# Weight rows dealt in neighbouring twos, and the second pair's inputs loaded ahead of the value weights, in a two-layer graph kernel

**Profile.** How to read it: one execution, slowest core, us unless ns; L and a number is a source line. 1 busy time by engine, 2 the same in 40 slices (tenths; PEclk the granted TensorE clock), 3 DMA queues, 4 the chain that set the end, 5 groups by cost and what they waited for, 6 DMA issues and landing times.

```text
span 102.4 us, 1931 instructions; the slowest of 8 cores (100.0 to 102.4 us)
## 1 busy us (share of the span) xinstructions
PE 93.4 (91%) x530; PEld 78.1 (76%) x530; DVE 70.0 (68%) x271; ACT 62.1 (61%) x144; POOL 34.4 (34%) x65
## 2 busy tenths in 40 slices
PE   3994999999999999999999999999999989999840
PEld 3782989887889697898788989977778678887320
DVE  0702789769986884879782976468999673917790
ACT  5145377789969867695649777633953716366100
POOL 3123179758319304090012045005332700050400
PEclk9999999999999999999999999999999999999999
DMA  2469998860000000002000000000022002220014
GB/s 71 125 123 225 333 265 193 261 210 0 3 0 0 0 0 6 0 0 102 0 3 0 0 10 0 0 0 0 10 95 90 13 6 102 106 102 0 0 51 154
DMA packets 5666, 6.81 MB, mean 67 GB/s; under 512 B 789, under 2 KB 3862, under 8 KB 5656
## 3 DMA queue, kind: packets, MB, share of 16 engines
q1 hardware_dynamic: 5656, 6.69, 22.0%
HBM read 4.60 MB, written 2.10 MB: 65 GB/s over the span
## 4 chain that ended last, share of the span: by engine, by line
PE 74%; DMA 7%; DVE 7%; issue 3%; ACT 3%; SPq 2%; DVEq 1%; ACTq 0%
PE h_bank L920 8%; PE h_bank L923 7%; PE h_bank L921 7%; DMA adjts<-adjt_dram 7%; PE turn_bank L929 6%; PE part_bank L1057 5%; PE qkv_bank L994 5%; PE part_bank L1063 5%; PE part_bank L920 5%; PE qkv_bank L1001 4%; PE qkv_bank L995 4%; PE part_bank L923 4%; PE part_bank L921 4%; PE qkv_bank L1011 4%; PE h_bank L1084 2%
## 5 line engine op out<-in xcount | busy, mean ns | idle before, releaser
L472 ACT ACTIVATE h<-h_bank,rstd 128x512 f32<-128x512 f32 x16 | 11.0, 690 | 15.7 <-PE h_bank L923 15.5
L281 POOL TENSOR_TENSOR h<-h,const_all 128x512 f32<-128x512 f32 x8 | 10.3, 1291 | 21.4 <-ACT h L472 21.4
L920 PE MATMUL h_bank<-w_hi,h_hi 128*128 128x512 f32 x32 | 14.2, 443 | 0.3 <-DVE h_lo L706 0.3
L921 PE MATMUL h_bank<-w_lo,h_hi 128*128 128x512 f32 x32 | 12.6, 395 | 0.0
L929 PE MATMUL turn_bank<-ident,xn 128*128 128x128 f32 x64 | 10.4, 285 | 0.2 <-DVE xn L616 0.2
L994 PE MATMUL qkv_bank<-w_hi,h_hi 128*128 128x384 f32 x28 | 10.1, 359 | 0.2 <-ACT h_hi L406 0.2
L1063 PE MATMUL part_bank<-u,alpha 128*128 128x256 f32 x32 | 9.7, 401 | 0.6 <-DVE u L730 0.6
L737 DVE SCALAR_TENSOR_TENSOR hb<-part_bank,rinv,h 128x256 f32<-128x256 f32 x16 | 7.5, 478 | 3.8 <-PE part_bank L1063 3.6
L923 PE MATMUL h_bank<-w_hi,h_lo 128*128 128x512 f32 x32 | 10.0, 394 | 0.0
L1057 PE MATMUL part_bank<-p2s,alpha 128*128 128x257 f32 x32 | 9.8, 392 | 0.2 <-DVE hb L737 0.2
L995 PE MATMUL qkv_bank<-w_lo,h_hi 128*128 128x384 f32 x28 | 9.5, 338 | 0.0
(11 more groups left out here) (94 smaller groups left out, 215.2 us busy)
## 6 DMA issues: line engine op xcount, KB each, us to landing
xs<-x_dram SPq DMA_DIRECT2D x7, 256.0 KB, 7.5
out_dram<-xs SPq DMA_DIRECT2D x7, 256.0 KB, 2.0
adjts<-adjt_dram SPq DMA_DIRECT2D x8, 128.0 KB, 6.1
w_f<-w_wk_dram SPq DMA_DIRECT2D x3, 256.0 KB, 5.2
xs<-x_dram SPq DMA_DIRECT2D x2, 128.0 KB, 2.2
w_f<-wv_t_dram SPq DMA_DIRECT2D x1, 256.0 KB, 5.4
wvt_f<-w1v_t_dram SPq DMA_DIRECT2D x1, 256.0 KB, 7.0
out_dram<-xs SPq DMA_DIRECT2D x2, 128.0 KB, 1.8
```

Source lines behind the costliest of these rows:

```text
L281: pool.tensor_tensor(out=h01[:, p % R3, :, 0:D], in0=h01[:, p % R3, :, 0:D], in1=const_all[:, 0:D].unsqueeze(1).broadcast_to([P, G, D]), o ...
L472: act.activation(h01[:, p % R3, g], h01_bank[:, g], ACT.Copy, scale=rstd1[:, p, g:g + 1]).then_inc(h01_saved[g], 1)
L920: nc.tensor.matmul(out_, h_hi[:, c, g], w_hi_[:, c], start=c == 0, stop=False)
L921: nc.tensor.matmul(out_, h_hi[:, c, g], w_lo_[:, c], start=False, stop=False)
```

**Timings so far.**

| what | value |
|---|---|
| median of 3 runs | 104.21 us (103.88 to 107.14) |
| the profiled execution's own time | 104.21 us |
| its span, slowest of 8 cores | 102.4 us (100.0 to 102.4) |
| PE busy | 93.4 us, 91% of the span |
| DVE busy | 70.0 us, 68% |
| ACT busy | 62.1 us, 61% |
| POOL busy | 34.4 us, 34% |
| layer 1's centring, line 428, on ACT | 7.2 us in 16 instructions, 501 ns each |
| PE's share of the chain that ended last | 74% |
| DMA `adjts<-adjt_dram` in that chain | 7% |
| DMA packets, under 2 KB | 5666, 3862 |

**Task.**

```python
def _L0_gnn_ref(x, adj_matrix, W_qk, W_v):
    q, k = jnp.split(jnp.einsum('bnd,ed->bne', x, W_qk), 2, axis=-1)      # ATT_DIM 64
    v = jnp.einsum('bnd,ed->bne', x, W_v)
    scores = jnp.einsum('bnd,bmd->bnm', q, k) * inv_scale
    w = jax.nn.softmax(jnp.sum(scores * adj_matrix, axis=-1, keepdims=True), axis=1)
    return w * v

def _L1_gnn_ref(X, A, Wv, bv, aw, ab, Wk, bk):
    Xw = X @ Wv + bv
    sj, si = Xw @ aw[:d, 0], Xw @ aw[d:, 0]
    e = jax.nn.leaky_relu(sj[:, None, :] + si[:, :, None] + ab[0], negative_slope=0.2)
    alpha_matrix = A * jnp.exp(e)
    transition = alpha_matrix / (jnp.sum(alpha_matrix, axis=-1, keepdims=True) + 1e-12)
    H, Xk = 0, X
    for k in range(3):
        H = H + Xk @ Wk[k] + bk[k]
        Xk = jnp.einsum('bij,bjd->bid', transition, Xk)
    return jax.nn.relu(H)

h = jnp.maximum(_layernorm(x, axis=-1), 0.0); x = x + _L0_gnn_ref(h, adj, ...)
h = jnp.maximum(_layernorm(x, axis=-1), 0.0); x = x + _L1_gnn_ref(h, adj, ...)
# x: (128, 128, 256) float32, adj: (128, 128, 128)
```

**Change tried.** Three things change together. First, every weight's 256 rows go to partitions as `(p c)` where they went as `(c p)`: partition p takes rows 2p and 2p + 1, which lie side by side in memory, and the centrings write their output features in the same order, with a stride of two elements on the side that is read. Second, the two graphs of pair 1 are loaded each by itself, ahead of the value weights, and pair 1's layer 0 is normed, turned and split graph by graph in the manner of pair 0, on DVE and with both turn banks; pair 0's adjacency is multiplied ahead of its value product. Third, layer 1's centring of every pair moves from ACT to DVE, and the lists of all engines are written in a new order (the new list has 13 warm-up multiplications of the identity, the old one 18).

```diff
-            wk_v = w1_wk.rearrange("k (c p) e -> k p c e", p=P)
+            wk_v = w1_wk.rearrange("k (p c) e -> k p c e", c=C)
...
-                sp.dma_start(w0_f[:, :, E2:QKV], wv_t.rearrange("(c p) e -> p c e", p=P)).then_inc(wv_in, 16)
+                sp.dma_start(w0_f[:, :, E2:QKV], wv_t.rearrange("(p c) e -> p c e", c=C)).then_inc(wv_in, 16)
...
             load_first_x(0)
             load_first_x(1)
-            load_w0()
+            load_wqk()
             load_adjt(0)
-            load_x(1)
+            load_second_x(0)
+            load_second_x(1)
+            load_wv()
             load_x(2)
+            load_adjt(1)
             load_w2()
             load_fold()
-            load_adjt(1)
             load_x(3)
             load_biases()
             load_w01()
...
+        wvt_by_c = wvt_f[:, :, :].rearrange("p k (q c) -> p k c q", c=C)
+        def by_chunk(t):
+            return t.rearrange("n (c q) -> n q c", c=C)
+        def as_stored(t):
+            return t.rearrange("n (q c) -> n q c", c=C)
...
-                    last = act.activation(xn0[:, p % R2, g], xs[:, p, g], ACT.Relu, bias=nm0[:, p, g:g + 1])
+                    last = act.activation(by_chunk(xn0[:, p % R2, g]), as_stored(xs[:, p, g]), ACT.Relu, bias=nm0[:, p, g:g + 1])
...
+            def split_second_h0(g):
+                act.wait_ge(second_turned[g], 1)
+                act.activation(h0_hi[:, 1, :, g], first_turn_h[g][:, :, g], ACT.Copy).then_inc(second_hi[g], 1)
...
-            def center1(p):
-                if p >= R2:
-                    act.wait_ge(tr1_done, p - R2 + 1)
-                act.wait_ge(nm1_ready, p + 1)
-                for g in range(G):
-                    last = act.activation(xn1[:, p % R2, g], xs[:, p, g], ACT.Relu, bias=nm1[:, p, g:g + 1])
-                last.then_inc(xn1_ready, 1)
...
+            def second_norm(g):
+                dve.wait_ge(x_second[g], 16)
+                dve.bn_stats(out=stats0[:, 1, g], in_=xs[:, 1, g]).then_inc(second_stats[g], 1)
...
+                dve.tensor_scalar(out=by_chunk(xn0[:, 1, g]), in0=as_stored(xs[:, 1, g]), scalar1=mv0[:, 1, g, 0:1], scalar2=0.0,
+                                  op0=ALU.subtract, op1=ALU.max).then_inc(second_xn[g], 1)
+            def split_second_h0(g):
+                dve.wait_ge(second_hi[g], 1)
+                dve.tensor_tensor(out=h0_lo[:, 1, :, g], in0=first_turn_h[g][:, :, g],
+                                  in1=h0_hi[:, 1, :, g].bitcast(F32), op=ALU.subtract).then_inc(second_lo[g], 1)
...
-            def negate_mean1(p):
+            def center1(p):
+                if p >= R2:
+                    dve.wait_ge(tr1_done, p - R2 + 1)
                 dve.wait_ge(mv1_ready, p + 1)
-                dve.tensor_scalar(out=nm1[:, p], in0=mv1[:, p, :, 0], scalar1=-1.0, scalar2=None,
-                                  op0=ALU.mult).then_inc(nm1_ready, 1)
+                for g in range(G):
+                    last = dve.tensor_scalar(out=by_chunk(xn1[:, p % R2, g]), in0=as_stored(xs[:, p, g]), scalar1=mv1[:, p, g, 0:1],
+                                             scalar2=0.0, op0=ALU.subtract, op1=ALU.max)
+                last.then_inc(xn1_ready, 1)
...
+            def second_turn(g, **free):
+                (turn0_free, turn1_free)[g](**free)
+                pe.wait_ge(second_xn[g], 1)
+                turn(first_turn_h[g], xn0[:, 1], (g,)).then_inc(second_turned[g], 1)
...
             first_qk(0)
             first_qk(1)
-            warm_up(1)
+            adjacency_k(0, 0)
+            adjacency_k(0, 1)
+            warm_up(2)
+            second_turn(0, first=1)
+            warm_up(4)
+            scores_to_rows(0, second=1)
+            warm_up(2)
             first_v(0)
-            adjacency_k(0, 1)
-            adjacency_k(0, 0)
+            second_turn(1, first=1)
             first_v(1)
-            scores_to_rows(0, first=1)
-            warm_up(8)
             softmax_to_columns(0)
-            warm_up(4)
-            transpose_xn0(1, x1=1)
-            fold_logit_weights(first=1)
+            qkv_hi(1, 0)
+            qkv_lo(1, 0)
             qkv_hi(1, 1)
-            qkv_hi(1, 0)
-            transpose_xn1(0, fold=1)
-            qkv_lo(1, 1)
-            qkv_lo(1, 0)
-            transpose_xn0(2, h0=1)
...
```

More of the change, by code:

```diff
@@ L115, in build @@
         x_first = sem_g("x_first")
-        x_in = [None] + [sem(f"x_in{p}") for p in range(1, PAIRS)]
+        x_second = sem_g("x_second")
+        x_in = [None, None] + [sem(f"x_in{p}") for p in range(2, PAIRS)]
         adjt_in = [sem(f"adjt_in{p}") for p in range(PAIRS)]
@@ L393, in center0 @@
                     act.wait_ge(first_turned, G)
-                if p > R2:
-                    act.wait_ge(tr0_done, p - R2)
-                act.wait_ge(nm0_ready, p)
+                if p == R2 + 1:
+                    for g in range(G):
+                        act.wait_ge(second_turned[g], 1)
+                if p > R2 + 1:
+                    act.wait_ge(tr0_done, p - R2 - 1)
+                act.wait_ge(nm0_ready, p - 1)
                 for g in range(G):
-                    last = act.activation(xn0[:, p % R2, g], xs[:, p, g], ACT.Relu, bias=nm0[:, p, g:g + 1])
+                    last = act.activation(by_chunk(xn0[:, p % R2, g]), as_stored(xs[:, p, g]), ACT.Relu, bias=nm0[:, p, g:g + 1])
                 last.then_inc(xn0_ready, 1)
+            def split_second_h0(g):
+                act.wait_ge(second_turned[g], 1)
+                act.activation(h0_hi[:, 1, :, g], first_turn_h[g][:, :, g], ACT.Copy).then_inc(second_hi[g], 1)
             def split_h0(p):
-                act.wait_ge(tr0_done, p)
+                act.wait_ge(tr0_done, p - 1)
                 if p > R2:
@@ L493, in _ @@
             split_h0(2)
+            save_qkv(1, 1)
+            center0(3)
             split_w01()
[L495 to L500, removed]
+            split_h0(3)
+            split_h1(0)
+            split_logit_weights()
             save_qkv(2, 0)
             save_qkv(2, 1)
-            leaky_logits(0)
+            save_constants()
+            softmax_exp(1)
+            save_p2(0, 0)
@@ L534, in _ @@
+            split_h0(5)
+            split_h1(2)
             save_qkv(5, 1)
             softmax_exp(4)
+            save_qkv(5, 0)
+            split_h1(3)
+            save_h01(2, 0)
+            save_p2(2, 0)
             save_h01(2, 1)
+            split_h0(6)
+            save_p2(2, 1)
+            split_h0(7)
+            leaky_logits(2)
+            edge_exp(2)
+            save_h01(3, 0)
+            save_qkv(6, 1)
+            softmax_exp(5)
+            save_qkv(6, 0)
+            save_p2(3, 1)
@@ L537, in _ @@
+            split_h1(4)
+            save_qkv(7, 0)
+            save_qkv(7, 1)
+            softmax_exp(6)
+            save_h01(4, 0)
+            save_p2(4, 1)
+            split_h1(5)
+            softmax_exp(7)
             save_h01(3, 1)
-            save_p2(2, 0)
-            center1(4)
-            softmax_exp(5)
             save_p2(3, 0)
[L542 to L547, removed]
@@ L565, in _ @@
-            save_p2(5, 0)
-            edge_exp(4)
-            save_h01(4, 1)
+            save_h01(5, 1)
+            leaky_logits(4)
+            edge_exp(4)
+            save_h01(5, 0)
+            split_h1(6)
+            save_p2(5, 0)
+            save_p2(5, 1)
+            split_h1(7)
+            save_p2(6, 1)
+            save_p2(6, 0)
             leaky_logits(5)
             edge_exp(5)
[L570 to L573, removed]
@@ L754, in _ @@
             first_norm(1)
+            second_norm(0)
+            scores(0)
+            split_second_h0(0)
+            second_norm(1)
+            score_bias(0)
             split_w0()
[L756 to L759, removed]
             statistics0(2)
             softmax(0)
-            negate_mean0(1)
             moments0(2)
+            split_second_h0(1)
+            negate_mean0(2)
             make_x1(0)
-            negate_mean0(2)
+            statistics0(3)
             statistics1(0)
+            moments0(3)
             moments1(0)
-            negate_mean1(0)
-            split_h0(1)
+            negate_mean0(3)
+            split_h0(2)
+            center1(0)
             fold_logit_weights()
-            statistics0(3)
+            scores(1)
             fold_constants()
-            moments0(3)
-            negate_mean0(3)
+            split_h0(3)
             split_h1(0)
-            split_h0(2)
-            scores(1)
             statistics0(4)
             score_bias(1)
+            statistics0(5)
             moments0(4)
+            statistics0(6)
             negate_mean0(4)
-            statistics0(5)
             softmax(1)
[L784 to L788, removed]
             scores(2)
             statistics0(7)
-            split_h0(3)
-            edge_weights(0)
+            moments0(5)
+            make_x1(1)
+            negate_mean0(5)
             moments0(6)
```

(194 more changed lines are left out.)

321 lines of the change are left out of this document (135 added, 186 removed).

**Outcome.** The edit cost 5.6% of the run time.

The changed kernel takes 110.16 us (median of 4 runs, 109.57 to 110.59) where the kernel before takes 104.52 us (median of 4 runs, 103.88 to 107.14). The ratio is 1.056, with a 95% interval of 1.047 to 1.064: it is slower by 5.6%.

What follows compares the result with a forecast made beforehand. TensorE was taken to bound the kernel from 14.82 us on, so only the start could be won: 104.2 - 3.0 (earlier start) + 0.5 (DVE's added work) = 101.7 us, range 99.7 to 104.0 us.

Steps and rivals of the forecast that it cites:

- The start: TensorE dense from 10.0 us, 3.0 us won: Ahead of pair 1's turn: value weights land at about 10 us, TensorE then dense, 11.8 against 14.82 us, 3.0 us off.
- The 14.82 us from which the forecast counted: Kernel before: the time pair 1 is turned, from which TensorE has hardly a gap until the tail.
- pair 0's softmax was to be done when the value weights land: Start: adjacency lands at about 7 us, so pair 0's scores and softmax are done when value weights land, about 10 us.
- The end follows the start, with TensorE dense behind it: From pair 1's turn to the tail: TensorE has hardly a gap, so the 3.0 us won ahead come off the path.
- Half a microsecond for VectorE's added work: Layer 1's centrings on DVE, 0.35 us a graph, 5.7 us in all, packed closer by the earlier start: 0.5 us given back.
- The strided centring was priced at nothing on either engine: Centrings written in the dealt feature order: the stride costs nothing on either engine.
- the larger packets help the loads: Weight loads: the larger packets of the dealt weights help a little; no size given.
- The way to the other side: DVE, loaded by centrings, holds TensorE's splits 0.7 us in each of eight pairs: 107.3 us; chance of slower 0.06.

**Why the prediction was wrong.**

The kernel was forecast at 101.7 us, 3 us faster at the start and 0.5 us given back; it took 110.16 us against 104.52 us. The main cause is that the new order lets TensorE run dry between 16 and 24 us, behind VectorE operations that are held by GpSimd's long ones and behind centrings that the new layout made slower, and that its clock then falls to half on the cores that end last. From pair 1's first split product (the first multiplication of its layer 0 by split weights) to the end every core took 85.9 to 86.2 us before; in the changed kernel it was 88.6 us where the clock stayed up and 92.4 us on the slowest core. Filling the gap with idle multiplications alone brought the ratio to the kernel before from 1.056 to 1.034; leaving out GpSimd's long operations and undoing the layout together brought it to 1.006. In the kernel before, leaving out the same GpSimd operations changed nothing (0.994, interval 0.988 to 1.001).

**The start: TensorE dense from 10.0 us, 3.0 us won.** Forecast was that the value weights land at 10.0 us and that TensorE goes on from there without a gap into pair 1. This step failed on every core. The value weights did land early, on the slowest core at 3.9 + 5.0 = 8.9 us and nowhere later than 10.2 us. But the value product began at 14.17 us there, and between 10.2 and 13.6 us on the others. It stands in TensorE's list behind eight fillers, a turn of pair 1 and the turn of the scores, and these ran before it whatever had landed. The timeline of the slowest core of the changed kernel (start us, us, engine, line):

```profile
3.89 0.55 SPq L197 DMA_DIRECT2D w_f<-wv_t_dram  x1
```

```profile
10.01 1.17 PE L1135 MATMUL h_bank<-ident 128*128 128x128 f32 x4
...
11.40 1.91 PE L1135 MATMUL h_bank<-ident 128*128 128x128 f32 x8
...
13.32 1.06 PE L1135 MATMUL h_bank<-ident 128*128 128x128 f32 x4
...
14.17 1.12 PE L1019 MATMUL part_bank<-w_f,h_f 128*128 128x256 f32 x4
```

The fillers take 4.1 us here, and 2.3 us on core 0. By the forecast's sum pair 1's first split product was to begin at 10.0 + 2.2 + 0.3 = 12.5 us; it began between 13.2 and 16.5 us over the cores, and between 14.1 and 16.4 us before. The mean over the cores went from 15.4 to 14.7 us, and the slowest core began it at 16.41 us before and at 16.45 us now. Even this comparison flatters the changed kernel by 0.95 us, as the product that folds the logit weights stood ahead of this point before and stands behind it now. The 14.82 us from which the forecast counted was the start of one late core; in the same trace another core began the same turn at 12.50 us.

Two things held the start back that the forecast put at nothing. First, pair 0's softmax was to be done when the value weights land. On the five cores with the earlier start TensorE waited 0.5 to 0.7 us for it behind the first value products (core 4 of the changed kernel):

```profile
12.84 0.84 DVE L702 TENSOR_SCALAR wprob<-wexp,wrec 2x128 f32<-2x128 f32 x1
13.74 0.22 PE L1072 MATMUL turn_bank<-ident,wprob 2*128 2x2 f32 x1 [0.54 <-DVE wprob L702]
```

This multiplication of the softmax took 0.27 us before; on seven of the eight cores it took 0.83 to 0.84 us, beside GpSimd's split of the query, key and value weights. So by these rows an earlier value product alone would not have brought the split product forward there.

Second, on cores 5, 6 and 7 the identity multiplications took about 0.24 us each until 12.5 us or later, against 0.13 us on the others from 8.6 to 9.6 us on; these are the three cores whose split product began at 15.5 to 16.5 us, and two of them ended last. Before, all eight cores were at 0.12 us by 11.6 us. In the traces with the gap filled and with rows and strides put back, too, the two slowest cores are the two with the slow multiplications. Why these cores stay slow is not settled. TensorE stood idle for 0.4 to 1.4 us between 4 and 8 us on them, and for 0.2 us at most before, but one core with 0.9 us of idle time got up to speed. No run filled those first microseconds.

**The end follows the start, with TensorE dense behind it.** This is the step that cost most. One core with an equal start shows it without any fall of the clock: core 4 began pair 1's product at 13.9 us and ended at 102.6 us, where before it began at 14.1 and ended at 100.0 us. Of these 2.8 us the folding product is 0.95 us and the idle time between 16 and 20 us 1.2 us (1.3 us, and 0.1 before). The half microsecond of idle time that is new between 32 and 40 us is made up for by as much that is gone between 40 and 80 us. The last 0.6 us is longer busy time of TensorE, which the rows don't put down to one cause. On the cores that ended last TensorE stood idle for 1.8 us between 16 and 24 us, and the gap was followed by 6 to 7 us at the granted clock 0.50, which is 3.3 us more. The forecast had no term for the gap and none for the clock.

**Half a microsecond for VectorE's added work.** VectorE's centrings of layer 1 were priced at 0.35 us a graph; on the slowest core they took 0.46 us at the least and 0.54 us on average. The full share of VectorE was read rightly as a risk (4.00 of 4 us between 16 and 20 us on core 4), but not what the risk was: part of that busy time is an operation being held. An update of `x` that takes 0.48 us took up to 2.2 us beside GpSimd, and a negated mean of 0.15 us took 1.32 us. Layer 1's centring was not put back on ScalarE by itself, so its own share of the loss is not known.

**The strided centring was priced at nothing on either engine.** This was wrong. With the same shape and only the written places alternating, ScalarE took 748 ns instead of 498, VectorE 0.46 to 0.48 us instead of 0.35. With GpSimd's long operations out of the way, undoing layout and stride moved the ratio from 1.034 to 1.006, of which, by the traces, about 1.1 us a core is the layout's and the stride's own price. That the larger packets help the loads could not be seen: the value weights landed 5.0 to 6.3 us after their issue in the changed kernel and 5.4 to 7.2 us with the rows as before, and yet that kernel's undisturbed cores were about 1 us faster.

**The way to the other side.** What could make the kernel slower was named as VectorE holding the splits by 0.7 us in each of the eight pairs, for 107.3 us. The engine was right and the place was not: the loss falls nearly whole into the first 30 us, with 0.6 us or less of idle time on any core from there to 80 us.

What stays open is how the gain at the start could be had. With GpSimd's five operations left out and the layout undone, the kernel is level with the one before and not faster: pair 1's first split product began at 13.2 to 15.8 us, at most 0.6 us earlier at its latest than before, and the part behind it took 87.2 us or more, 0.95 us of it the folding product that used to stand ahead. No run ended the softmax earlier, and none took away the slow multiplications of the first 12 us.

**What to carry to other kernels.**

Before an operation is moved to another place in an order that is full, look at what GpSimd runs at that moment: a VectorE operation can last as long as GpSimd's whole run of operations. Here it befell updates with two SBUF inputs, and small ones on a few values (0.15 us became 4.40 us). Look at each short instruction whose duration is far from its median.

A gap on TensorE of 1 to 2 us may cost three more behind it, on some cores and in some executions only, and the slowest core sets the time. Read all cores, not one, and test such a gap by filling it with idle multiplications: if a kernel gets faster by added work and its clock stays up, it was the clock.

A transfer that lands earlier brings nothing when its consumer stands in the list behind fillers, or when what follows the consumer waits for something else, as for the softmax here.

**What the hardware showed unexpectedly.**

- An addition of one number to another on VectorE lasted 4.40 us, to the end of five GpSimd operations that ran without a break, and 0.15 us when GpSimd's long operations were left out.
- Writing alternately to two places 128 elements apart, with float32 and 128x256 elements, took ScalarE 748 ns instead of 498 ns, and VectorE 462 to 468 ns instead of 354 ns.
- Cores that are idle for nearly the same time between 16 and 20 us part ways: cores 0 and 4 (1.3 us idle) kept a clock of 1.00, core 1 (1.3 us idle) fell to 0.57 between 20 and 24 us.
- The same multiplications of the identity took 0.24 us each on core 7 at 11.4 us and 0.13 us each on core 0 at 9.6 us, though the profile's clock reads 1.00 in both places. On one core of the run without GpSimd's long operations the profile does record a fall there, to 0.50 from 10.1 to 11.3 us, behind 2 us in which TensorE waited for the adjacency; four multiplications then took 1.17 us, as four did on core 7. So core 7 was most likely at the 1.2 GHz level too, but its own rows don't show it.
